# Recurrent attention layer with a gated MLP on eight cores: one more head of the value mix on VectorE, and an earlier first load of the MLP's normalisation

**Profile.** The page is one execution under the profiler, slowest core; times in us unless marked ns, Lnnn a source line. Parts: engine busy times, 40 slices in busy tenths (PEclk is TensorE's granted clock), DMA queues, the critical chain, the costliest instruction groups (busy, mean ns, idle before and its releaser), DMA issues.

```text
span 3657.1 us, 28016 instructions; the slowest of 8 cores (3629.1 to 3657.1 us)
## 1 busy us (share of the span) xinstructions
PE 2090.1 (57%) x9600; PEld 950.9 (26%) x9600; DVE 1083.4 (30%) x3324; ACT 758.8 (21%) x852; POOL 634.2 (17%) x699
## 2 busy tenths in 40 slices
PE   0924323322234224019399999339847999943987
PEld 0312101110021002015244444014313444410433
DVE  1235552332714346960211212300021112123000
ACT  4252104310053103002422222000033222210000
POOL 0213370034600434550000000000000000000000
PEclk9956656665556556559699999569978999965998
DMA  6599999999999991102244444764533444467443
GB/s 128 92 130 136 119 118 128 144 117 118 122 126 124 119 132 24 23 0 47 92 150 151 183 161 150 138 195 154 168 115 126 174 151 183 161 149 178 154 163 127
DMA packets 134092, 472.75 MB, mean 129 GB/s; under 512 B 11584, under 2 KB 93504, under 8 KB 97600
## 3 DMA queue, kind: packets, MB, share of 16 engines
q0 software_dynamic: 41152, 361.90, 50.0%
q1 hardware_dynamic: 50432, 75.50, 7.3%
q10 hardware_dynamic: 42368, 33.56, 3.7%
HBM read 589.55 MB, written 142.61 MB: 200 GB/s over the span
## 4 chain that ended last, share of the span: by engine, by line
PE 51%; DMA 12%; DVE 9%; POOL 8%; another core or an unknown queue 8%; ACT 7%; issue 3%; ACTq 0%; DVEq 0%; POOLq 0%; SPq 0%
PE p L994 12%; PE p L999 12%; PE p L1206 12%; PE p L375 7%; DMA U<-S 4%; POOL PSCR L772 3%; PE p L840 3%; DMA XBa<-XBAT 3%; DVE U L1093 2%; DVE TMP L752 2%; POOL PSCR L774 2%; PE p L433 2%; DMA S<-U 1%; POOL PSCR L777 1%
## 5 line engine op out<-in xcount | busy, mean ns | idle before, releaser
L752 DVE SCALAR_TENSOR_TENSOR TMP<-QP,KP 128x128 bf16<-128x128 bf16 x1024 | 228.1, 288 | 331.5 <-POOL SBf L782 304.3
L1206 PE MATMUL p<-WA,U 128*128 128x512 bf16 x1024 | 234.4, 388 | 143.0 <-DMA U<-S 122.6
L1020 DVE TENSOR_TENSOR U<-GT,p 128x512 bf16<-128x512 bf16 x128 | 88.0, 688 | 758.3 <-ACT GT L1012 758.3
L1012 ACT ACT_TABLE_LOAD x128 | 164.2, 1283 | 686.3 <-PE p L999 675.7
L646 PE MATMUL pT<-IDENTs,SBf 128*128 128x128 bf16 x128 | 15.0, 289 | 435.1 <-POOL SBf L782 288.1
L994 PE MATMUL p<-XNT,WA 128*128 128x512 bf16 x1024 | 235.2, 383 | 18.0 <-DMA W3A<-W3Bd 18.0
L1206 PE MATMUL p<-WB,U 128*128 128x512 bf16 x1024 | 231.5, 385 | 8.7 <-DMA WB<-W2Bd 8.7
L999 PE MATMUL p<-XNT,W3B 128*128 128x512 bf16 x1024 | 231.5, 379 | 0.0
L999 PE MATMUL p<-XNT,W3A 128*128 128x512 bf16 x1024 | 231.5, 379 | 0.0
L994 PE MATMUL p<-XNT,WB 128*128 128x512 bf16 x1024 | 231.5, 379 | 0.0
L375 PE MATMUL p<-WA,XNT 128*128 128x512 bf16 x768 | 196.5, 415 | 0.0
(11 more groups left out here) (160 smaller groups left out, 2758.0 us busy)
## 6 DMA issues: line engine op xcount, KB each, us to landing
W1Bd<-W1T POOLq DMA_DIRECT2D x32, 1024.0 KB, 121.2
W3Bd<-W3T POOLq DMA_DIRECT2D x32, 1024.0 KB, 147.8
W2Bd<-W2T POOLq DMA_DIRECT2D x32, 1024.0 KB, 143.8
WA<-W1Bd POOLq DMA_DIRECT2D x32, 1024.0 KB, 5.3
W3A<-W3Bd POOLq DMA_DIRECT2D x32, 1024.0 KB, 8.2
WB<-W1Bd POOLq DMA_DIRECT2D x32, 1024.0 KB, 5.1
W3B<-W3Bd POOLq DMA_DIRECT2D x32, 1024.0 KB, 7.2
WA<-W2Bd POOLq DMA_DIRECT2D x32, 1024.0 KB, 5.1
```

The source lines that it names most:

```text
L752: ins = v.scalar_tensor_tensor(ATMP[:, j * 128:(j + 1) * 128], qsl, 1.0 / 64.0, ksl, op0=ALU.mult, op1=ALU.mult, accum_out=ROWS[:, 96 + h ...
L1012: upt[("silu", a_)] = tk.inc(a.activation(GT[:, (a_ % 2) * 512:(a_ % 2) * 512 + t_chunk], pu[:, :t_chunk], AF.Silu), "ac")
L1020: upt[("gate", a_)] = tk.inc(v.tensor_tensor(U[:, a_ * t_chunk:(a_ + 1) * t_chunk], GT[:, (a_ % 2) * 512:(a_ % 2) * 512 + t_chunk], pl_[:, ...
L1206: last = t.matmul(bank[:, :], U[:, a_ * t_chunk + ts * 128: a_ * t_chunk + (ts + 1) * 128], buf[:, al * 1024 + dc * 512: al * 1024 + (dc + ...
```

**Timings so far.**

| what | value |
|---|---|
| time, median of 2 runs | 3665.89 us (3656.12 to 3675.65) |
| the profiled execution's own time | 3658.72 us |
| span of its slowest core | 3657.1 us |
| granted TensorE clock, mean | 0.774 |
| 740 to 1020 us: DVE, GpSimd busy; DMA share | 120 us, 128 us; 1.00 |
| 1460 to 1700 us: DVE, GpSimd busy; DMA share | 152 us, 95 us; 0.10 |
| end of the last chunk's products and mix, start of the output projection | 1626 us, 1630 us |
| last matmul of the output projection, first matmul of the MLP | 1758 us, 1823 us |

**Computes.**

```python
xn = layernorm(x)
q = rope(xn @ Wq.T + bq)      # 16 heads of 128
k = rope(xn @ Wk.T + bk)      # 8 heads, each used by two q heads
v = xn @ Wv.T + bv            # 8 heads, each used by two q heads
p = einsum('...d,ed->...e', x / norm(x), R)          # for q and k
qp, kp = concatenate([sin(p), cos(p)]) / sqrt(128)
kv = einsum('bhsf,bhsd->bsfd', kp, v)                # sum over heads, token by token
out = einsum('bhsf,bsfd->bhsd', qp, kv)
s = out.reshape(b, s, 2048) @ Wo.T + bo
hidden = fwht(silu(xn @ W1.T) * (xn @ W3.T))         # 8192 wide
x = x + s * silu(hidden @ W2.T)
```

**Patch.** The value mix is split 4 and 4: DVE takes heads 0 to 3 as two pairs, and each pair uses `TMP1` and `TMP2`; GpSimd takes heads 4 to 7. And in the first MLP chunk the normalisation's loads and its first reads wait for the end of the attention stage (`attn_done`) and no longer for the end of the output projection (`p4b_done`).

```diff
-        HSPL = 3
+        HSPL = 4
...
                 for hp in range(0, HSPL, 2):
-                    grp = [(hp, TMP1)] + ([(hp + 1, TMP2)] if hp + 1 < HSPL else [])
-                    tk.wait(v, DVE, tk.tok("dv"))
-                    for hh, tmp in grp:
+                    tk.wait(v, DVE, tk.tok("dv"))
+                    for hh, tmp in ((hp, TMP1), (hp + 1, TMP2)):
                         abb = bass.AP(ROWS, 96 + hh * 8, [[160, 128], [1, 8], [0, 128]])
                         ins = v.tensor_tensor(tmp[:, :], vfull, abb, op=ALU.mult)
                     tk.inc(ins, "dv")
...
             emit_ln_chunk(blk, XOWN, orow0, pT, pT_free,
-                          extra_war=tuple(p5_war))
+                          extra_war=tuple(attn_done if oc2 == 0 else p5_war))
```

More of the change, by code:

```diff
@@ L625, in p3m @@
                         tk.wait(v, DVE, tk.tok("dv"))
-                        for hh, tmp in grp:
+                        for tmp in (TMP1, TMP2):
                             ins = v.tensor_tensor(tmp[:, :w], tmp[:, :w],
```

**Forecast.** Full DMA engines bound the first three chunks, DVE's pace the last chunk, a ScalarE chain what follows the load. Terms 2 + 4.5 + 3.9 + 5 = 15.4 us off 3665.9 us; predicted 3650 us, range 3634 to 3664 us.

**Effect.** New time over old: 0.9966, so close to no change.

The kernel with the change took 3643.35 us (median of 39 runs) against 3655.65 us before (38 runs). The ratio is 0.9966 with a 95% interval of 0.9953 to 0.9979: 12.4 us less, between 7.7 and 17.2 us, worked out with 3655.65 us. The change is faster, by far less than 2%. The profiled execution took 3641.1 us, with a span of 3639.6 us on its slowest core, core 6 (before: 3657.1 us, core 2). (In some executions one die runs at a lower clock and takes longer; the ratios leave these out.)

The account below looks back on a forecast made before the run.

Parts of the forecast that it names:

- The first three chunks give nothing: First three attention chunks: DMA engines full, TensorE waits for weights behind the casts, so a shorter GpSimd mix ends nothing earlier.
- 2 us at the end of the third chunk: End of the third chunk: TensorE waits 2.2 us for the mix after its own matmuls; 2 us to be had.
- 1.5 us in each of three tiles: Last chunk: DVE's first pair loses about 3 us, second pair costs 1.6 us more than the single head; 4.5 us together.
- 3.9 us behind the last tile: Behind the last chunk's last tile: GpSimd's mix alone on the chain loses a 4.7 us head, gives back 0.8 us.
- 5 us for the load: Behind the output projection: the normalisation's first load is done early, ScalarE starts about 5 us earlier, all following shifts.
- The way to a slower kernel: Last chunk: DVE's second pair takes 8.0 us against 2.7; three tiles lose 16 us, the rest gains 11 us: 3671 us.

**Why the prediction was right.**

**The main cause.** The 12.4 us come from two places. In the last chunk of attention, where no casts run, the split of the value mix into 4 heads on VectorE and 4 on GpSimd takes 5.5 us off the time from the first to the last tile (130.5 to 125.0 us, on every core), and in the median 0.7 us off the part before it. And the normalisation's first load, issued before the output projection ends, takes 5.1 us off the gap behind it (7.1 to 2.0 us). That is 11.3 us. With the new split and the old load the cores' mean span fell by 5.0 us, and with the old split and the early load by 7.5 us, each with a standard error near 1 us: together 12.5 us.

**The sum** of 15.4 us (2 for the end of the third chunk, 4.5 for three tiles of the last chunk, 3.9 behind its last tile, 5 for the load) and the time of 3650 us were forecast; 12.4 us (7.7 to 17.2) and 3643.35 us were measured. Term by term the traces show about 0, 3.2, 3.8 and 5.1 us, 12.1 us in all; of the 3.2 us, the first tile's part shows only in the median of the stages. The forecast started from a base of two runs at 3665.9 us; 38 runs gave 3655.65 us. From the base of 38 runs the forecast gain gives 3640.3 us. The base was 10 us too high and the gain 3 us too large, so the two errors partly cancel in the 3650 us. The forecast range of 3634 to 3664 us also holds the time of the kernel before, so the time alone tests little; the stages do.

**"The first three chunks give nothing": right, and the reason is shown.** The argument was that the DMA engines are full there and TensorE waits for weights that stand behind the casts of the MLP weights in one queue. Between the first and the last tile of these chunks 1028.2 us passed before and 1030.6 us after. With the casts taken out, the same edit of the mix made this stretch 41.6 us shorter (753.3 to 711.7 us). With the casts in place TensorE waits 42 us less for GpSimd's mix and 48 us more for projection weights (medians of the cores). The 5.0 us by which the first mix comes earlier (354.5 to 349.5 us) go the same way: with the new split and the old load the projection before the last chunk starts at 1387.3 us, as before. That the casts are the reason is shown; whether by the full engines or by the order in the queue is not, since both went with the casts. The profile could mislead here: GpSimd's share of the chain that ended last fell from 8% to 5% of the span, 100 us or so, and the kernel gained 12.

**"2 us at the end of the third chunk": right where it exists, but it counts little.** On the slowest core TensorE waited 2.2 us for the mix there, and after the change on no core. But it was so on three of eight cores only; on the others the matmuls, late because of their weights, ended last anyway. The start of the projection that follows scatters by 10 us in each kernel, so the 2 us can't be seen in the median. They were counted as a full term of the sum from one core's row.

**"1.5 us in each of three tiles": right in mechanism, too large in size.** The argument was that VectorE's first pair of heads gets shorter, since GpSimd is done earlier, and its second pair costs more than the single head did. In a middle tile the first pair fell from 7.7 to 4.9 us and the second pair cost 1.8 us more than the single head: 1.0 us. In the first tile it was 1.2 us (from the start of its products to the start of the next tile's 44.68 us before and 43.44 us after). Together 3.2 us and not 4.5 us. The estimate took the first tile's 8.0 us for all tiles and put the second pair at 1.6 us more, not 1.8.

**"3.9 us behind the last tile": right.** The argument was that GpSimd's mix alone is on the path there and loses a head of 4.7 us, less 0.8 us for VectorE's fourth head beside it. GpSimd's mix up to the transposes took 26.5 us with five heads and 22.7 us with four: 3.8 us. The 0.8 us came too: GpSimd's first two heads take 12.8 us and not 12.0 us.

**"5 us for the load": right.** The argument was that the first load is long done when ScalarE wants it, and that all behind shifts with it. The gap between the last matmul of the output projection and ScalarE's first work of the normalisation fell by 5.1 us, and what comes behind kept its length when the load alone was changed (55.9 against 56.2 us), so nothing was handed on to the first weights of the MLP, whose buffer is free only when the normalisation is done.

**The way to a slower kernel,** a second pair of heads that meets GpSimd's traffic and takes 8 us, did not come about: the pair takes 4.5 us, since GpSimd is done before it starts.

**What stays open.** With the mix changed in chunks one to three alone, the kernel was 0.3% slower (ratio 1.0032, 1.0009 to 1.0054, resting on four of its twelve runs), and its cores' mean span 1.7 us longer with a standard error of the difference of 1.2 us. No stage of its one trace shows a loss. The early load alone gave 7.5 us in the cores' mean span (error of the difference 1.1 us), where its stage shows 5.1 us. The MLP took 3.7 us longer after the full change than before (1826.2 against 1822.5 us), inside the cores' scatter; no run tells whether that is more than scatter.

**What to carry to other kernels.**

A place on the chain that ended last is no promise: before an engine's work is shortened, ask what the next wait in that stage would be, and whether a full DMA queue would take the time up. Here 12 of 16 tiles gave nothing for that reason, and the four tiles beside an almost idle DMA (share 0.10) gave all of the mix's gain. When two engines share work and slow each other, price the moved piece by rows with and without the neighbour running. A load that waits for an old guard, wider than its buffer needs, is worth its whole latency if the engine that reads it has nothing else to do.

**What the runs showed of the hardware.**

VectorE and GpSimd slow each other. The wrap of the angles takes 7.0 us on VectorE with GpSimd idle and 18.8 us beside GpSimd's mix. Timeline of VectorE before, first tile of the last chunk, alone:

```profile
1443.68 0.42 DVE L694 TENSOR_TENSOR SBf<-SBf,TMP 128x512 bf16<-128x512 bf16 x1
...
1445.22 0.28 DVE L699 TENSOR_SCALAR TMP<-QKT 128x512 bf16<-128x512 bf16 x1
```

and in the next tile, beside GpSimd:

```profile
1472.28 1.96 POOL L772 TENSOR_TENSOR PSCR<-VB,ROWS 128x1024 bf16<-128x1024 bf16 x1
1472.59 1.93 DVE L694 TENSOR_TENSOR SBf<-SBf,TMP 128x512 bf16<-128x512 bf16 x1
...
1477.05 1.89 POOL L772 TENSOR_TENSOR PSCR<-VB,ROWS 128x1024 bf16<-128x1024 bf16 x1
1477.11 1.98 DVE L699 TENSOR_SCALAR TMP<-QKT 128x512 bf16<-128x512 bf16 x1
```

Each time VectorE's instruction starts just behind one of GpSimd's and ends just behind its end (1474.24 and 1474.52, 1478.94 and 1479.09). GpSimd loses less: a head takes it 4.7 us alone and 6.4 us when VectorE's mix starts beside it. The Trainium skill, page "SBUF — State Buffer", section "SBUF: two separate sides", says that the port pair that the two engines share is an exclusive lock, held for a whole instruction, and not a split of bandwidth. These rows agree: VectorE's instructions end 0.28 and 0.15 us behind GpSimd's, where alone they take 0.42 and 0.28 us.
